# A chunked gated delta rule with MLP on one core: pipeline by batches of four chunks, triangles inverted by row parity, no fill products

**Profiler page.** The page is one execution under the profiler, slowest core; times in us unless marked ns, Lnnn a source line. Parts: engine busy times, 40 slices in busy tenths (PEclk is TensorE's granted clock), DMA queues, the critical chain, the costliest instruction groups (busy, mean ns, idle before and its releaser), DMA issues.

```text
span 666.0 us, 21542 instructions
## 1 busy us (share of the span) xinstructions
PE 598.7 (90%) x9350; PEld 510.1 (77%) x9350; DVE 348.7 (52%) x885; ACT 305.8 (46%) x533; POOL 151.3 (23%) x169
## 2 busy tenths in 40 slices
PE   4669999996999998999999997999989799999997
PEld 3558877885787887878788886787778587788886
DVE  0784504494254669644445687435447956435442
ACT  3343258331246644664566545555544225345343
POOL 1055735232222221113213220141221001001000
PEclk8699999998697999899899998998989979999999
DMA  5820001102000110210000102100001020000000
GB/s 176 224 65 1 3 1 18 49 2 57 10 14 10 21 39 10 52 24 2 19 11 14 45 10 44 31 2 19 10 10 49 10 57 19 10 2 10 10 10 6
DMA packets 49039, 19.58 MB, mean 29 GB/s; under 512 B 38064, under 2 KB 45488, under 8 KB 48944
## 3 DMA queue, kind: packets, MB, share of 16 engines
q1 hardware_dynamic: 48944, 18.20, 11.6%
HBM read 12.94 MB, written 5.24 MB: 27 GB/s over the span
## 4 chain that ended last, share of the span: by engine, by line
PE 66%; DVE 16%; issue 9%; ACT 3%; DMA 3%; POOL 2%; SPq 2%; DVEq 0%; POOLq 0%
PE bank L1185 18%; PE bank L1210 8%; PE bank L1375 5%; PE recur_ps L1323 5%; DVE prod L977 4%; PE bank L1220 4%; DVE unit L980 3%; PE bank L1255 3%; PE recur_ps L1311 2%; PE bank L1282 2%; PE bank L1246 2%; PE bank L1256 2%; PE recur_ps L1333 2%; PE recur_ps L1292 2%; PE recur_ps L1300 2%
## 5 line engine op out<-in xcount | busy, mean ns | idle before, releaser
L1185 PE MATMUL bank<-x,w_taps 128*128 128x256 f16 x1728 | 219.0, 282 | 9.0 <-DVE w_taps L892 5.9
L1185 PEld LDWEIGHTS bank<-x,w_taps 128*128 128x128 f16 x1728 | 165.9, 100 | 42.5 <-issue 11.1
L608 POOL TENSOR_TENSOR sq<-kq 128x512 f32<-128x512 f32 x64 | 69.0, 1078 | 284.5 <-ACT kq L707 267.0
L707 ACT ACTIVATE kq<-bank 128x512 f32<-128x512 f32 x64 | 38.2, 597 | 78.6 <-PE bank L1185 78.4
L1210 PE MATMUL bank<-x,w_taps 128*128 128x256 f16 x576 | 73.9, 275 | 0.0
L1210 PEld LDWEIGHTS bank<-x,w_taps 128*128 128x128 f16 x576 | 52.8, 98 | 7.8
L980 DVE TENSOR_TENSOR unit<-unit,prod 128x30 f32<-128x30 f32 (+14 forms) x120 | 46.6, 389 | 4.1
L999 DVE TENSOR_TENSOR keyd<-bank,dend 128x512 f32<-128x512 f32 x32 | 22.1, 690 | 44.0 <-PE bank L1282 43.8
L977 DVE TENSOR_TENSOR prod<-unit 128x30 f32<-128x30 f32 (+14 forms) x120 | 42.6, 355 | 2.1
L638 POOL TENSOR_TENSOR state_g<-state,decay_end 128x256 f32<-128x256 f32 x32 | 20.4, 637 | 101.6 <-DVE state L1028 101.6
L1100 DVE SCALAR_TENSOR_TENSOR h<-bank,h 128x512 f16<-128x512 f32 x32 | 22.0, 687 | 38.8 <-ACT h L801 33.4
(11 more groups left out here) (150 smaller groups left out, 943.3 us busy)
## 6 DMA issues: line engine op xcount, KB each, us to landing
kq<-in_L_attn_conv_k SPq DMA_DIRECT2D x8, 256.0 KB, 8.7
kq<-in_L_attn_conv_q SPq DMA_DIRECT2D x8, 256.0 KB, 9.2
scratch<-nmat SPq DMA_DIRECT2D x64, 32.0 KB, 1.7
unit<-scratch SPq DMA_DIRECT2D x4, 512.0 KB, 3.4
scratch<-unit SPq DMA_DIRECT2D x16, 128.0 KB, 2.2
umat<-scratch SPq DMA_DIRECT2D x64, 32.0 KB, 2.0
nmat<-in_L_attn_x SPq DMA_DIRECT2D x4, 256.0 KB, 3.5
xres<-in_L_attn_x SPq DMA_DIRECT2D x16, 64.0 KB, 1.9
```

The source lines that it names most:

```text
L608: nc.gpsimd.tensor_tensor(sq[:, pos % 2, :].rearrange("p (n t) -> p n t", t=2 * C), src, src, ALU.mult).then_inc(sq_done, 1)
L707: nc.scalar.activation(batch_of(b, HEADS[pos]), ps, ACT.Silu, scale=1 / W_SCALE).then_inc(silu_done, 1)
L1185: last = mm(proj_bank[proj_use[b, pos] % 2][:, slot * BT:(slot + 1) * BT], w_taps[:, 2 * pos + slot, w_part, j, :], x16[:, x_part, b * BT ...
```

**Old kernel.**

| what | value |
|---|---|
| time, median of 3 | 670.68 us (670.58 to 674.09) |
| profiled execution, its own time | 667.77 us |
| its span | 666.0 us |
| mean granted TensorE clock | 0.944 |
| TensorE (PE) busy | 598.7 us, 90% |
| VectorE (DVE) busy | 348.7 us, 52% |
| ScalarE (ACT) busy | 305.8 us, 46% |
| GpSimd (POOL) busy | 151.3 us, 23% |

**Task.**

```python
q = l2norm(silu(causal_conv4(x @ Wq)))       # 8 heads of 128
k = l2norm(silu(causal_conv4(x @ Wk)))
v = silu(causal_conv4(x @ Wv))               # 8 heads of 32
beta, alpha = 2 * sigmoid(x @ Wb), exp(-exp(A_log) * softplus(x @ Wa + dt_bias))
def step(state, inp):                        # over the 2048 tokens, per head
    retained = einsum('bhvk,bhk->bhv', state, k_t)
    state = a4 * (state - b4 * retained[..., None] * k_t) + b4 * v_t[..., None] * k_t
    return state, einsum('bhvk,bhk->bhv', state, q_t)
out = out * rsqrt(mean(out * out) + eps) * o_norm_w * silu(x @ Wg)
x = layernorm(x + out @ Wo)
h = relu(s0 * [x, -x] @ sign(k0)) * 2
h = relu(s1 * h @ sign(k1)) * 2
x = layernorm(x + s2 * h @ sign(k2))
```

**Modification.** The time line is laid out anew. Projections ahead of chunk 0 are those of batches 0 and 1 and eight of the nine steps of batch 2 (before: batches 0 to 2 and six steps of batch 3), and START is -82 in place of -134. The later batches' projections are spread over 4.61 chunks each, from chunk 0 on (before: 4 chunks each, from chunk 3 on). Triangles are inverted per batch: 64 blocks, each held twice, on partitions 0 to 63 with its even rows and on 64 to 127 with its odd rows, in a new tile `xinv`, while `unit` keeps the unchanged triangle. There are eight inversions of 60 operations each, with half the rows in each, where there were four. The scratch tensor is halved, the transfers to and from it are per batch, and they are split by parity on the inverted side. `amat` has 5 slots in place of 7. The fill steps are gone.

```diff
-INV = 1 + 2 * (B - 2)
+INV = 4 + 2 * (B - 2)
-SLOTS = 7
+SLOTS = 5
-START = -134.0
-FILL_CHUNK = (0.3, 0.6, 1.5, 4.3, 4.6, 5.2, 10.5, 11.5, 12.5, 13.5)
-FILL_TAIL = 24
+START = -82.0
+SPREAD = 4.61
...
+    def blocks_in(t, b):
+        for n in range(TPB):
+            put(t + 0.1 * n, "block", (TPB * b + n) // TPG, (TPB * b + n) % TPG)
...
+    def step(t, b, pos, span):
+        put(t, "begin", b, pos)
+        put(t + span / 2, "proj", b, pos)
+        if pos < NSTEP - 1 and pos % 2:
+            put(t + span + 3.3, "norm2", b, pos // 2)
+    t, behind = START, 0
+    for pos in range(NSTEP):
+        step(t, 0, pos, 3.0)
+        t += 3.0
+        if pos % 4 == 3:
+            for n in range(2):
+                step(t, 1, behind, 2.0)
+                behind += 1
+                t += 2.0
+    for pos in range(behind, NSTEP):
+        step(t, 1, pos, 3.2)
+        t += 3.2
...
+    for n in range(TPB):
+        relate(START + 40.0 + 4.0 * n, n)
+        relate(START + 66.0 + 5.0 * n, TPB + n)
+    put(START + 52.0, "units", 0, 0)
+    invert(START + 55.0, 0, 18.0)
+    blocks_in(START + 76.0, 0)
...
+    cross(START + 78.0, 0)
+    project(2, lambda pos: START + 56.0 + 3.2 * pos if pos < 8 else 7.0 * (pos - 8))
-    project(3, lambda pos: START + 102.0 + 4.0 * pos if pos < 6 else -9.0 + 18.0 * (pos - 6))
...
+        if c % CPB == 0:
+            put(t + 3.0, "gate", c // CPB, 0)
+            cross(t + 9.0, tile + 1)
...
+    for b in range(1, batches):
+        t = PHASE * CPB * b
+        if b >= 2:
+            for n in range(TPB):
+                relate(t - 70.0 + 6.0 * n, TPB * b + n)
+            put(t - 50.0, "vals", b, 0)
+        put(t - 57.0, "units", b, 0)
+        invert(t - 52.0, b, 37.0)
+        blocks_in(t - 11.0, b)
+        cross(t - 6.0, TPB * b)
+    for b in range(3, batches):
+        project(b, steady(4.0 + PHASE * SPREAD * (b - 3), PHASE * SPREAD))
-    for b in range(4, batches):
-        project(b, steady(PHASE * (4 * b - 13), PHASE * 4))
     end = PHASE * CPG * groups
     finish(end + 2, groups - 1, TPG - 1)
-    n = 0
-    for c in range(CPB * batches - 12, CPB * batches):
-        for at in FILL_CHUNK:
-            put(PHASE * c + at, "fill", n, 0)
-            n += 1
-    for k in range(FILL_TAIL):
-        put(end + k * 28.0 / FILL_TAIL, "fill", n + k, 0)
...
+        xinv = sb("xinv", [P, B // 2, B])
-        scratch = nc.dram_tensor("scratch", (2, 2, P, B * B), F32, kind="Internal").ap()
+        scratch = nc.dram_tensor("scratch", (2, 2, P // 2, B * B), F32, kind="Internal").ap()
...
+            def units(b):
...
+                for q in range(2):
+                    sp.dma_start(xinv[side(q), :, :], parity(scratch[0, b % 2], q)).then_inc(unit_in, 16)
+                    sp.dma_start(unit[side(q), :, :].rearrange("p i t -> p (i t)"), scratch[0, b % 2]).then_inc(unit_in, 16)
...
+                n, rows = B - 1 - i, (i + 1) // 2
+                cut = prod[:, 0:rows * n].rearrange("p (r t) -> p r t", t=n)
...
+                vec.tensor_tensor(cut, over(xinv[:, 0:rows, i], n), unit[:, i, i + 1:B].unsqueeze(1).to_broadcast([P, rows, n]),
                                   ALU.mult).then_inc(inv_step, 1)
...
+                vec.tensor_tensor(xinv[:, 0:rows, i + 1:B], xinv[:, 0:rows, i + 1:B], cut, ALU.add).then_inc(inv_step, 1)
...
-            def fill(n):
-
-                if n == 0:
-                    pe.wait_ge(silu_done, NSTEP * (NT // TPB))
-                for k in range(4):
-                    mm(proj_bank[n % 2][:, 0:BT], w_taps[:, 0, 0, k, :], x16[:, 0, k:BT + k], start=(k == 0), stop=(k == 3))
```

More of the change, by code:

```diff
@@ L117, in steady, with relate @@
         return lambda pos: t + span * pos / NSTEP
-    def relate(t, s, j):
+    def relate(t, tile):
+        s, j = tile // TPG, tile % TPG
         put(t, "decay", s, j)
@@ L123, in relate, with invert, cross @@
         put(t + 5.0, "scores", s, 2 * j + 1)
-    def invert(t, s, span):
+    def invert(t, b, span):
         for i in range(1, B - 1):
-            put(t + span * (i - 1) / (B - 2), "invert", s, i)
-        put(t + span, "blocks", s, 0)
-    def cross(t, s, j):
+            put(t + span * (i - 1) / (B - 2), "invert", b, i)
+        put(t + span, "blocks", b, 0)
+    def blocks_in(t, b):
+        for n in range(TPB):
+            put(t + 0.1 * n, "block", (TPB * b + n) // TPG, (TPB * b + n) % TPG)
+    def cross(t, tile):
+        s, j = tile // TPG, tile % TPG
         put(t, "turn", s, j)
@@ L140, in finish @@
             put(t + at * scale, name, s, j)
[L142 to L148, removed]
-    for b in range(2):
[L150 to L162, removed]
+    def step(t, b, pos, span):
[3 more added lines that the diff above has]
+            put(t + span + 3.3, "norm2", b, pos // 2)
@@ new lines, in order @@
+    t, behind = START, 0
[10 more added lines that the diff above has]
+        t += 3.2
+    put(START + 37.0, "cum", 0, 0)
+    for b in range(2):
+        put(START + 39.5 + 19.5 * b, "logs", b, 0)
+        put(START + 42.5 + 19.5 * b, "cneg", b, 0)
+        put(START + 52.0 + 14.0 * b, "vals", b, 0)
@@ L163, in order @@
+    for n in range(TPB):
[4 more added lines that the diff above has]
+    blocks_in(START + 76.0, 0)
     for hh in range(2):
-        put(START + 104.0 + 3 * hh, "keys", 0, hh)
+        put(START + 56.0 + 3 * hh, "keys", 0, hh)
     for k, name in enumerate(("read", "readq", "gpq")):
-        put(START + 108.0 + 1.5 * k, name, 0, 0)
-    cross(START + 125.0, 0, 0)
-    project(3, lambda pos: START + 102.0 + 4.0 * pos if pos < 6 else -9.0 + 18.0 * (pos - 6))
@@ L170, in order @@
[L170 to L202, removed]
@@ L203, in order @@
-    for b in range(4, batches):
-        project(b, steady(PHASE * (4 * b - 13), PHASE * 4))
+        put(START + 60.0 + 1.5 * k, name, 0, 0)
+    cross(START + 78.0, 0)
+    project(2, lambda pos: START + 56.0 + 3.2 * pos if pos < 8 else 7.0 * (pos - 8))
+    for c in range(CPG * groups):
+        t = PHASE * c
+        tile, odd = c // 2, c % 2
+        for name, ahead, at in CHUNK:
+            if c + ahead < CPG * groups:
+                put(t + at, name, (c + ahead) // CPG, (c + ahead) % CPG)
+        if c + 2 < CPG * groups:
+            put(t + 6.0, "keys", (c + 2) // CPG, (c + 2) % CPG)
+        if c % CPB == 0:
+            put(t + 3.0, "gate", c // CPB, 0)
+            cross(t + 9.0, tile + 1)
+        if odd and c + 1 < CPG * groups:
+            finish(t + PHASE, tile // TPG, tile % TPG)
@@ L236, in post_ln_block @@
     on_pe = program(steps, "pe")
-    ring_use, proj_use, pair_use, logs_before = {}, {}, {}, {}
+    ring_use, proj_use, pair_use, logs_before, pairs_before = {}, {}, {}, {}, {}
     for st in on_pe:
@@ L244, in post_ln_block @@
             pair_use[s, i] = len(pair_use)
-            logs_before[s, i] = s if s >= 2 else 0
+            logs_before[s, i] = len(pairs_before)
+        elif name == "logs":
+            pairs_before[s] = len(pair_use)
         if name in ("gate", "vals", "decay", "scores", "cross1", "cross2", "keys", "turn_o", "mix", "split",
@@ L385, in post_ln_block @@
         scores_done = sem("scores_done")
-        unit_out, unit_in = sem("unit_out"), sem("unit_in")
+        unit_out, unit_in = [sem(f"unit_out{j}") for j in range(TPG)], sem("unit_in")
         block_out = [sem(f"block_out{j}") for j in range(TPG)]
@@ L485, in _, with parity @@
             sp.dma_start(k2_raw, k2.rearrange("(a p) f -> p a f", p=P)).then_inc(ld_mlp, 16)
+            def parity(ap, q):
+                return ap.rearrange("u (k r t) -> u k r t", r=2, t=B)[:, :, q, :]
             def to_units(s, j):
+                b = (TPG * s + j) // TPB
                 sp.wait_ge(scores_done, 2 * (TPG * s + j) + 2)
[L490 to L493, removed]
+                if b >= 2:
+                    sp.wait_ge(unit_in, 16 * 4 * (b - 1))
+                for n in range(4):
+                    u = (4 * (j % TPB) + n) * H
+                    sp.dma_start(scratch[0, b % 2, u:u + H, :].rearrange("h (i t) -> i h t", t=B),
+                                 nmat[n * B:(n + 1) * B, j, :, n % 2 * B:(n % 2 + 1) * B]).then_inc(unit_out[j], 16)
@@ new lines, in units @@
+            def units(b):
+                for tile in range(TPB * b, TPB * b + TPB):
+                    sp.wait_ge(unit_out[tile % TPG], 16 * 4 * (tile // TPG + 1))
+                    if b >= 1:
+                        sp.wait_ge(block_out[(tile - TPB) % TPG], 16 * 2 * ((tile - TPB) // TPG + 1))
+                if b == 0:
+                    sp.wait_ge(mlpw_done, 2)
+                for q in range(2):
+                    sp.dma_start(xinv[side(q), :, :], parity(scratch[0, b % 2], q)).then_inc(unit_in, 16)
+                    sp.dma_start(unit[side(q), :, :].rearrange("p i t -> p (i t)"), scratch[0, b % 2]).then_inc(unit_in, 16)
@@ new lines, in blocks @@
+            def blocks(b):
+                sp.wait_ge(inv_step, INV * (b + 1))
```

(62 more changed lines are left out.)

**Forecast.** TensorE was taken to bound the kernel: 145 us to the first state, 355 for 23 chunks, 96 for the last eight and 25 of tail sum to 621, and 3 above the span gives 624 us, range 602 to 648.

**Effect.** The kernel now needs 3.9% more time.

The changed kernel takes 696.73 us (median of 4 runs, 695.29 to 700.66) where the kernel before took 670.63 us in the same series: a ratio of 1.039, 95% interval 1.033 to 1.046. It is slower by 26 us.

The account below looks back on a forecast made before the run.

Parts of the forecast that it names:

- The earlier start: Ahead of the first chunk state: fewer projections there bring that state at about 145 us, 29 us earlier.
- 146 - 21 - 5 + 28: Ahead of the first state: 146 us TensorE work, less 21 moved, less 5 at half clock, plus 28 idle.
- VectorE "still under TensorE": Whole kernel: VectorE's 348.7 us grow to about 390, inversions to 130, under TensorE; may show in last inversions.
- 23 chunks "at 5% idle", 355 us: Chunks before the last eight: 140 us of projections plus 197 other TensorE work, at 5% idle 355 us.
- the 337 summed: TensorE work in the 23 chunks before the last eight, given as 140 us of projections plus 197 us.
- 197 us of work beside the projections: The 23 chunks' share of 253 us other TensorE work; the last eight hold some 7.5 us each.
- The last eight chunks at 12 us each, 96 us: Chunks without projections: 7.5 us of work each, waits of finishing chain and recurrence show; 12 us each, 96 us.
- What leaves TensorE counts: Last twelve chunks and tail: removing 73.9 us of fills from bounding TensorE counts, unless something else takes its place.
- The other side: Last chunks at 1.2 GHz take 18 us each, VectorE delays other chunks 1 us each: 692 us; slower, chance 0.03.

**Why the prediction was wrong.**

**The earlier start.** The forecast had chunk 0's state 29 us earlier; it came 21 us earlier (153.3 us against 174.3). The direction held and the size was 8 us too good. Three of the 8 are a slip: the forecast's terms, 146 - 21 - 5 + 28, give 148 and not 145. TensorE then worked 122.4 us there where they have 120, and was idle 30.9 where they have 28. These 21 us were then lost again behind it.

**VectorE "still under TensorE".** This is the step that failed. Its size was right (forecast 390 us of busy time, measured 389.6; inversions 130 forecast, 136.7 measured), but the forecast compared shares of the span and concluded that VectorE would not show. VectorE runs its program in order, and an inversion is a chain of 60 operations of which each waits for the one ahead. The operations `gpk` and `rhs`, from which the next chunk's `solve` starts, and the finishing chain's steps stand between them, and TensorE, in order as well, waits for those. The main cause of the 26 us is that the inversion per batch put both long waits for transfers and more chained work into VectorE's order:

- The waits. VectorE stood 47.8 us in 7 waits for the triangles (before: 7.1 in 3), because the first step of each inversion stands about 6 units behind the last scores while store and load take over 10 us. With the inversions of batches 1 to 7 begun 8 units later, the only edit, the kernel took 674.9 us instead of 696.7: 22 of the 26 us. Moved by 1.1 units, just enough to let `gpk`, `rhs` and the transposes go first, it took 686.2 us; the finishing chain still stood behind the wait, and TensorE waited 31.7 us for ScalarE's `z` in place of 9.2.
- The length. 480 operations of half the elements took 136.7 us where 240 took 89.2. With the waits mended and fills back, the kernel took 672.4 us; with the same 480 operations shortened by 36 us in all (part of the inversion left out) it took 642.9. In the kernel before, 240 chained extra operations, 51 us of VectorE's time, cost 56 us by the ratio (interval 33 to 79). By these rates, 0.8 or 1.1 us for each one, the 47.5 us that the change added are an estimated 39 to 52 us; that is argued from these two runs and was not measured alone. It is more than the 21 us that the earlier start gave.

The Trainium skill, in "VectorE: DVE Perf Modes", section "The TRN2 errata", says that an operation pays a fixed cost whatever its size, so that many small ones are dear. The trace agrees: 30 elements took 0.19 us and 240 took 0.41, so halving the rows took 0.41 to 0.29 us (126 elements) and not to 0.2. Drawn through the two sizes, a line gives an estimated 0.16 us that each operation takes whatever its size, so 240 more of them make 38 of the 47.5 us.

**23 chunks "at 5% idle", 355 us.** They took 397.4 us, the largest miss. TensorE's busy time there was 352.9 us against the 337 summed, and its idle time 44.5 us against 18. Of the idle time 22.2 us, in 6 waits, are for the transposes behind VectorE's waits. The clock is part of the busy time: in the 10 us behind the wait that ended at 506.15 us it was 0.50, where it was 1.00 in the 11 us up to 500, and with the inversions begun 8 units later the same chunks were busy 345.7 us, at 0.94 instead of 0.91. So about 7 of the 16 us go with the clock, and the other 9 are work that the forecast put too small. (Its 197 us of work beside the projections is itself a slip, as 253 less 8 times 7.5 is 193; with the 3 us above, the two slips nearly cancel in the sum.)

**The last eight chunks at 12 us each, 96 us.** They took 114.2 us. With fills back the clock rose from 0.66 to 0.91 and they still took 115.7, so the clock alone is not what was missing. VectorE has 61.7 us of work in them where before it had 43.2, as the last inversion now falls into them. With the fills back and the later start of the inversions they took 110.7 us, and with the inversion operations shortened as well 103.8. For the 8.5 us that are left above the 95.3 of before no run shows the cause.

**"What leaves TensorE counts."** The forecast took 73.9 us of fills off the bounding engine. In the kernel before, leaving them out alone made it 5 us slower, 674.5 us: the remaining work was busy 579.1 us instead of 524.8, and 43 of these 54 us lie in the last two stages, where the clock stood at 0.62 and 0.50 and had stood at 1.00. So about three quarters of the 73.9 us came back as longer work, and the rest, and more, as TensorE's idle time (67.3 to 95.4 us).

**The other side.** The forecast named as the way to slower both a half clock at the end and VectorE's extra operations delaying the recurrence, at 692 us, and gave it 3 chances in 100. Both mechanisms are in the trace. The clock was the smaller one; the waits for the transfers, which gave 22 us back when they were mended, were not in it: the forecast had not added up the way from the last scores to the first inversion step against the units between them. That its 692 lies near the measured 696.7 is luck: it has 144 us for the last eight chunks, which took 114.2, and 23 us for VectorE's delay in the other 23, which took 42 us more than forecast.

What stays open: the parts don't sum. The waits (22), the length (39 to 52) and the fills (2.5 to 5) less the start (21) make 43 to 58 us where 26 were measured. With the waits mended and the fills back, 672.4 us against 669.4 of the kernel before, only some 23 us were left for the length and all else. Either the rate is lower for this part, or the new places of the projections and the finer steps give some back; neither these, nor the five slots of `amat` in place of seven, were run alone.

**What to carry to other kernels.**

In a program of in-order engines an engine busy 52% of the time can set the pace: what counts is not its share but whether chained work on it stands ahead of the operations that the recurrence waits for. Before a stage is cut into halves that come twice as often, add up the fixed parts that come twice too: here the length of small operations and the way through DRAM, and give the consumer's place in the program that much distance. And work taken from TensorE need not be worth its length: leaving out 73.9 us of products that nobody read made the kernel before no faster, and the granted clock of its last two stages was 0.62 and 0.50 without them and 1.00 with them.

**What the runs showed of the hardware.**

An independent operation between two chained ones of VectorE cost next to nothing here: 240 operations of 0.22 us, 53 us by their lengths, raised its busy time by 14 us and the kernel's time not at all (ratio 0.995, 0.989 to 1.000), and the starts of the chained ones stayed 0.35 us apart. With a wait for the operation ahead of each, and of the next one for it, the same 240 added 51 us, and the starts lay 0.57 us apart. The Trainium skill, in "VectorE: DVE Perf Modes", section "The DRAIN you can't avoid", says that a next operation that is not held starts earlier. The trace agrees: the one without a wait on its neighbour started at 130.37 us, where that one ran until 130.46. The same section reports that in a row of eight copies a semaphore after each cost nothing extra. Between these small operations the wait did cost, 51 us of busy time in place of 14, and the measurement decides.

Some of VectorE's inversion operations took up to 1.1 us instead of 0.29. In the changed kernel 33 of the 480 took over 0.55 us, and the longer ones took 19 us in all above the median of their size; in the kernel before 18 of 240 did, and it was 10 us. In this stretch they coincide with GpSimd's 128x512 operations:

```profile
115.89 0.29 DVE L1013 TENSOR_TENSOR xinv<-xinv,prod 128x126 f32<-128x126 f32 x1
116.21 1.00 DVE L1010 TENSOR_TENSOR prod<-xinv,unit 128x119 f32<-128x119 f32 x1
117.25 1.01 DVE L1013 TENSOR_TENSOR xinv<-xinv,prod 128x119 f32<-128x119 f32 x1
```

```profile
115.99 1.09 POOL L634 TENSOR_TENSOR sq<-kq 128x512 f32<-128x512 f32 x1 [12.80 <-ACT kq L733]
117.04 1.08 POOL L648 TENSOR_TENSOR g_tri<-g,tri 128x512 f32<-128x512 f32 x1
```

Each of the two ends within 0.15 us of the end of the GpSimd operation beside it. The Trainium skill, "SBUF — State Buffer", section "SBUF: two separate sides", calls the port pair of the two an exclusive lock that is held for a whole instruction; these lines agree with it, though no run here took GpSimd's work away.
